# Cross-attention and a routed feed-forward: where VectorE does the router's gating steps

**Trace summary.** How to read it: one execution, slowest core, us unless ns; L and a number is a source line. 1 busy time by engine, 2 the same in 40 slices (tenths; PEclk the granted TensorE clock), 3 DMA queues, 4 the chain that set the end, 5 groups by cost and what they waited for, 6 DMA issues and landing times.

```text
span 345.4 us, 6774 instructions
## 1 busy us (share of the span) xinstructions
PE 317.6 (92%) x2012; PEld 276.9 (80%) x2012; DVE 291.3 (84%) x616; ACT 242.4 (70%) x876; POOL 231.4 (67%) x344
## 2 busy tenths in 40 slices
PE   6559679999999999999999999999999999989895
PEld 5337568888988888888878888888888888777785
DVE  4698978789989998989899998999898989787722
ACT  3549867877876778877767777678768877666501
POOL 5678999878885877667784788478857774444100
PEclk9689998999999999999999999999999999999999
DMA  4930130000100010001000100001000100010000
GB/s 148 328 113 14 60 106 0 2 1 15 32 3 0 18 47 0 3 15 48 0 2 1 45 16 0 0 15 46 0 0 1 33 0 2 0 31 3 0 15 17
DMA packets 6794, 10.19 MB, mean 30 GB/s; under 512 B 1008, under 2 KB 5488, under 8 KB 6768
## 3 DMA queue, kind: packets, MB, share of 16 engines
q1 hardware_dynamic: 6768, 9.88, 9.0%
HBM read 8.83 MB, written 1.05 MB: 29 GB/s over the span
## 4 chain that ended last, share of the span: by engine, by line
PE 63%; DVE 13%; ACT 7%; issue 6%; POOL 4%; DVEq 0%; ACTq 0%; POOLq 0%
PE ps_tr L949 8%; PE ps_pT L949 6%; PE ps_o L944 4%; PE ps_o L946 4%; PE ps_o L945 4%; PE ps_s L944 3%; PE ps_s L946 3%; PE ps_s L945 3%; PE ps_q L944 3%; PE ps_q L946 3%; PE ps_q L945 3%; DVE qprod L694 3%; PE ps_pT L946 3%; PE ps_pT L945 3%; PE ps_pT L944 3%
## 5 line engine op out<-in xcount | busy, mean ns | idle before, releaser
L614 ACT ACTIVATE probs<-ps_s,sbias,qscale 128x256 f32<-128x256 f32 x128 | 70.9, 562 | 38.6 <-DVE sbias L787 38.5
L248 POOL TENSOR_TENSOR qrot<-qprod 128x256 f32<-128x256 f32 x31 | 22.9, 737 | 42.4 <-DVE qprod L694 42.3
L665 DVE TENSOR_TENSOR pT_lo<-ps_pT,pT_hi 128x512 fp32r<-128x512 f32 x64 | 43.6, 686 | 5.8 <-ACT pT_hi L505 5.3
L505 ACT ACTIVATE pT_hi<-ps_pT 128x512 fp32r<-128x512 f32 x64 | 38.1, 595 | 9.7 <-PE ps_pT L949 9.1
L949 PE MATMUL ps_pT<-ident,probs 128*128 128x128 f32 x256 | 39.3, 276 | 4.3 <-DVE probs L817 3.0
L434 POOL TENSOR_TENSOR probs<-probs,rsums_pool 128x512 f32<-128x512 f32 x32 | 33.9, 1059 | 12.2 <-DVE rsums_pool L898 12.0
L694 DVE TENSOR_TENSOR qprod<-ps_q,q_tab 128x1024 f32<-128x1024 f32 x32 | 39.0, 1220 | 2.8 <-PE ps_q L946 1.4
L780 DVE TENSOR_REDUCE ps_o<-ps_s 128x2 f32<-128x512 f32 x64 | 41.3, 691 | 0.0
L944 PE MATMUL ps_s<-kT_lo,qT_hi 128*128 128x256 f32 x128 | 38.9, 304 | 0.9 <-DVE qT_lo L665 0.9
L949 PEld LDWEIGHTS ps_pT<-ident,probs 128*128 128x128 f32 x256 | 30.6, 141 | 11.1 <-DVE probs L817 4.9
L944 PE MATMUL ps_o<-w_lo,aT_hi 128*128 128x256 f32 x128 | 39.4, 308 | 0.1
(11 more groups left out here) (168 smaller groups left out, 1004.4 us busy)
## 6 DMA issues: line engine op xcount, KB each, us to landing
w_raw<-in_weights SPq DMA_DIRECT2D x10, 512.0 KB, 4.4
x_ln<-in_x SPq DMA_DIRECT2D x8, 128.0 KB, 2.0
ctx_raw<-in_ctxT SPq DMA_DIRECT2D x8, 128.0 KB, 2.3
x_res<-in_x SPq DMA_DIRECT2D x8, 128.0 KB, 2.1
out<-later_tokens SPq DMA_DIRECT2D x8, 128.0 KB, 1.9
ffn_in_w<-in_experts_in SPq DMA_DIRECT2D x1, 136.0 KB, 8.4
norm_w<-in_norms SPq DMA_DIRECT2D x1, 128.0 KB, 5.3
up_w<-in_experts_out SPq DMA_DIRECT2D x1, 128.0 KB, 8.3
```

The costliest lines, as they stand in the source:

```text
L505: return a_.activation(dst, src, ACT.Copy)
L614: ins = a_.activation(probs[:, h, :], ps_s[h // 2][:, (h % 2) * KEYS:(h % 2 + 1) * KEYS], ACT.Exp, bias=sbias[:, h:h + 1], scale=qscale[:, ...
L665: return v_.tensor_tensor(dst, src, hi.bitcast(F32), ALU.subtract)
```

**Old kernel.**

- time, median of 3: 345.58 us (345.2 to 345.95)
- profiled execution: 347.08 us, span 345.4 us
- TensorE busy: 317.6 us, 92% of the span
- VectorE busy: 291.3 us, 84%
- ScalarE busy: 242.4 us, 70%
- GpSimd busy: 231.4 us, 67%
- chain that ended last: TensorE 63%, VectorE 13%, ScalarE 7%, GpSimd 4%

**Reference program.**

```python
x = x + xattn(layernorm(x), ctx, Wq, Wk, Wv, Wo, q_norm_w, k_norm_w, pos, itok)
h = layernorm(x)
weights = softmax(h @ router_w.T)                 # 128 tokens x 8 experts
gate = weights * (weights is among its token's top 2, ties by index)
a = silu(einsum('bth,eih->beti', h, down_w))      # 8 experts x 16
x = x + einsum('beth,bte->bth', einsum('beti,ehi->beth', a, up_w), gate)
```

**Modification.** In the slots with `s == 3`, steps 0 to 4 of the gating move behind the keys' low half, one each behind `k_low`, `att_low`, `q_low`, `p_low` 0 and `v_low`. Steps 5 and 6 move into the next slot, in front of its query products. In the last slot of all (`n == TAIL_TO - 2`) they stay in their own slot. What is computed is the same.

```diff
                 if gating:
                     silu(g - s)
-                    gate_step(g - s, 0)
+                if s == 0 and 2 <= b <= B:
+                    gate_step(g - KV, 5)
+                    gate_step(g - KV, 6)
...
                     ln1_moments(g - s + 2 * KV)
-                if gating:
-                    gate_step(g - s, 1)
                 if n < GROUPS:
                     reciprocals(g, 0)
...
-                if gating:
-                    gate_step(g - s, 2)
                 if early_att(n):
                     att_low(g)
...
                     reciprocals(g, 1)
-                if gating:
-                    gate_step(g - s, 3)
...
                     k_low(g - s + KV + 2 * (s - 1), 1 - p, s - 2)
+                if gating:
+                    gate_step(g - s, 0)
                 if n == GROUPS:
                     add_experts(g, b)
                 if 1 <= n <= GROUPS and not early_att(n):
...
                 if gating:
-                    gate_step(g - s, 4)
+                    gate_step(g - s, 1)
...
                     v_low(g - s + KV, 1 - p, 0)
-                if gating:
-                    gate_step(g - s, 5)
                 if n + 1 < GROUPS:
                     q_low(g + 1)
                 if gating:
-                    gate_step(g - s, 6)
+                    gate_step(g - s, 2)
...
                     p_low(g, 0)
+                if gating:
+                    gate_step(g - s, 3)
                 if s == 3 and b + 1 < B:
                     v_low(g - s + KV, 1 - p, 1)
+                if gating:
+                    gate_step(g - s, 4)
+                if n == TAIL_TO - 2:
+                    gate_step(g - s, 5)
+                    gate_step(g - s, 6)
```

**After the run.** Slower: a run takes 0.64% more time than it did.

The changed kernel took 347.91 us (347.17 to 348.63, median of 5) where the kernel before took 345.58 us: a ratio of 1.0064, with a 95% interval of 1.0046 to 1.0082. That is 2.3 us slower, between 1.6 and 2.8 us.

What follows compares the result with a forecast made beforehand. In the router's slot VectorE was taken to end last, by half a microsecond, with TensorE waiting on it. Sum: 345.6 - 0.5 (router's slots) + 0.6 (last slot with queries) = 345.7 us, range 344.2 to 346.9.

Steps and rivals of the forecast that it cites:

- use up slack ahead of the query products: Other next slots: the two moved steps, about 0.45 us, only use up slack; the sum has no term for them.
- The drain: Last slot with queries: steps five and six move behind the last low half; gated activations' flip some 0.6 us later.
- The router's slot: TensorE's 0.52 us wait only moves from flip to projection, first step about 0.8 us; 0.5 us back over six slots.
- What the router's slots could give back: TensorE's wait over the whole run, 2.9 us in 5 times, as the most the steady slots can give back.
- The strongest way to the other side: First step costs its plain 0.4 us, aT_lo comes 0.4 us earlier in six slots: 343.8 us; chance of faster 0.28.

**Why the prediction was wrong.**

The prediction was 345.7 us, no change, in a range of 344.2 to 346.9 us. The kernel took 347.91 us, 2.3 us slower than before.

**The main cause is that gating steps 5 and 6 moved into the next slot**: in six slots they stand in front of its query products, and at the start of the drain behind the last low half of the probabilities. These two steps alone, moved so in the kernel before, gave 347.78 us against 345.45 us, the whole loss. With them back in their own slot and the rest of the change kept, the kernel took 346.26 us. Of the loss that the trace of the changed kernel shows, 1.3 us lie in the six slots and 0.84 us in the drain.

**The step that failed** is the one that let the two steps "use up slack ahead of the query products" and put nothing for it into the sum. Their length was read well, about 0.45 us forecast and 0.44 us measured. The slack was not read from any row. Behind the query products stand GpSimd's rotation of the queries and then TensorE's flip of them, which had about 0.25 us to spare: it came 0.43 us behind the flip of the probabilities before, and 0.61 us after. That makes about 0.2 us in each of five slots, 0.94 us in all. In the sixth, TensorE already waited 0.61 us for the scaled probabilities, which also come behind the query products, and that wait grew to 0.95 us; the slot got 0.36 us longer.

**The drain was seen and sized somewhat low.** The forecast had the flip of the gated activations 0.6 us later. From the start of the last router slot with queries, it came 0.81 us later, of which 0.61 us shows as a wait for act_g, and the stretch to the last sum got 0.84 us longer. With these two steps back in that one slot the stretch was 0.57 us shorter. The time, 347.34 us, is not clear of the changed kernel's.

**The router's slot went as forecast in five of six.** It was said that TensorE's 0.52 us wait for kT_lo, the low half of the keys, would go and only move to the output projection, because the first gating step, now between kT_lo and aT_lo, the low half of the attention, would meet GpSimd's scaling and take about 0.8 us. Its first mask took 0.63 us, until that scaling ended, the second 0.21 us, and TensorE waited 0.54 us for aT_lo. Five slots got 0.12 us shorter. The sixth got 0.27 us longer, which the forecast of a gain in all six missed: TensorE had waited for kT_lo five times and not in this slot, and step 0 had met no GpSimd work in it (0.22 us for a mask), where now it did (0.69 us). The forecast of 0.5 us back in the router's slots came out as 0.3 us.

**What held the masks up was GpSimd.** Beside its scaling and its rotation a mask took 0.63 and 0.68 us, against 0.21 us alone. The Trainium skill ("SBUF — State Buffer", section "Who interferes with whom") says that a VectorE instruction with two SBUF inputs contends with a GpSimd instruction that reads SBUF, and that the order in which they issue decides which of the two is blocked. The trace agrees: both masks began behind the GpSimd operation and ended within 0.1 us of its end.

**What the router's slots could give back was put too low.** The forecast took the 2.9 us of waits for kT_lo as the most. With steps 5 and 6 in the next slot in both, the kernel with steps 0 to 4 at their old places took 347.78 us, and the one with them moved and the first step behind aT_lo took 343.94 us: 3.8 us, of which the traces show 3.6 us in the six router slots. With the first step in front of aT_lo, as the change has it, nothing of this is left in the time (347.91 us).

**The strongest way to the other side** was put at faster, 343.8 us, if the first step cost its plain 0.4 us and aT_lo came 0.4 us earlier. The 343.94 us of the kernel with that step behind aT_lo come close to it by luck: 2.4 us were to be gained in the router's slots and 0.6 us lost in the drain, and against the kernel before the traces show 3.8 us gained there, 1.3 us lost in the slots behind them and 1.0 us in the drain. So the price of the first step's place was named, but not the way in which the time ended.

**What stays open:** with steps 5 and 6 back home, the kernel was still 0.8 us above the kernel before (0.2 to 1.7 us by its interval), while steps 5 and 6 alone cost the full 2.3 us. The two do not add up to the change's loss exactly. The trace of the first shows the sixth router slot 0.42 us longer, with TensorE's wait for aT_lo still in it, and one other router slot 0.4 us longer, in which VectorE stood 0.46 us between steps 5 and 6 for no cause that I found. Steps 5 and 6 behind the next slot's query products were not run.

**What to carry to other kernels.**

Work that is moved off one engine's critical stretch lands in front of something else. Follow what it then stands before through the other engines to the next wait of the bounding one, and take the slack there as a number from rows; here it was 0.25 us, against 0.44 us of added work. When a wait is to be removed, look at what the bounding engine needs next from the same engine: with kT_lo alone freed a router slot got 0.1 us shorter, with kT_lo and aT_lo together 0.7 us, in five of six. Edges, here the sixth router slot with the one behind it and the drain, had less slack than the steady slots and need rows of their own.

**What was not expected of the hardware.**

GpSimd's power operation did not hold VectorE's masks up. In the changed kernel's sixth router slot the product of two masks, both in SBUF, ran at its usual speed inside it:

```profile
289.75 1.01 POOL L398 TENSOR_TENSOR qscale<-qve,neg_half 128x4 f32<-128x4 f32 x1
```

```profile
289.85 0.21 DVE L922 TENSOR_TENSOR ties<-ties,earlier 128x64 f32<-128x64 f32 x1
```

In the other five router slots this product, beside the same operation, took 0.21 to 0.24 us. In the second, the addition of two masks that follows ran just as fast 0.89 us into it:

```profile
141.68 1.10 POOL L398 TENSOR_TENSOR qscale<-qve,neg_half 128x4 f32<-128x4 f32 x1
...
142.57 0.21 DVE L925 TENSOR_TENSOR beats<-beats,ties 128x64 f32<-128x64 f32 x1
```

The scaling of 128x512 held such an operation up to its end, while this one, on 128x4 elements and just as long, did not. The Trainium skill ("SBUF — State Buffer", section "SBUF: two separate sides") says that, of a VectorE operation with two SBUF inputs and a GpSimd operation that reads SBUF, the one that starts first gets the ports that both share for the whole instruction. These rows differ, as far as the rough spans of GpSimd allow, and the measurement decides for this case.
